# The delta rule's 64x64 inverse as two 32x32 blocks on four row strips of the array, and the next queries of latent attention in pieces

## What was changed

In the delta stage, the powers and the step from 16 to 32 are done on the two 32x32 diagonal blocks of each matrix: the four blocks of two heads lie on four strips of 32 partitions, and a product is 32 float32 matmuls of 32x32x32. The transpose of N now comes with a second set of matmuls that moves the blocks of N to their strips. The lower left block is moved by `lower_blocks`; the step from 32 to 64 is two products of that block alone (`couple`, `right_half`). Copies and additions between rounds take 256 columns in place of 512. ScalarE gets two more steps a pair, B64 and X11. In latent attention, the matmuls start when `wl` alone has come, the turning of the next queries is spread over four units on VectorE and two on ScalarE, their projections stand behind the transposes, and GpSimd scales both halves of a unit in one operation. The diff, cut to its core:

```diff
@@ latent_attention_stage @@
-            if 0 <= u and p + 1 < PAIRS and i in (2, 5):
-                return [2 * (p + 1) + (i == 5)]
+            if 0 <= u and p + 1 < PAIRS and i in (0, 4):
+                return [2 * (p + 1) + (i == 4)]
...
-            sp.dma_start(wl[:, :, :], w_lat).then_inc(lat_loaded, 16)
+            sp.dma_start(wl[:, :, :], w_lat).then_inc(wl_loaded, 16)
...
-                    for t in range(2):
-                        ins = pool.tensor_scalar(probs[u % 4][:, t, :], probs[u % 4][:, t, :], rden[u % 4][:, t:t + 1], None, ALU.mult)
-                    ins.then_inc(scaled, 1)
+                    pool.tensor_tensor(probs[u % 4][:, :, :], probs[u % 4][:, :, :], rden[u % 4][:, :, None].broadcast_to([P, 2, SEQ]),
+                                       ALU.mult).then_inc(scaled, 1)
...
-            pe.wait_ge(lat_loaded, 64)
+            pe.wait_ge(wl_loaded, 16)
...
+                turn(u - 3)
                 for n in project_slots(u):
                     project(n)
-                turn(u - 3)
...
-                for n in project_slots(u):
-                    take_plain(n)
+                for s in range(2):
+                    for n in project_slots(u - 1 - s):
+                        take_plain(n, s)
...
-                for n in project_slots(u):
-                    turn_queries(n)
+                for part in range(4):
+                    for n in project_slots(u - part):
+                        turn_queries(n, part)
@@ delta_stage @@
-        gu, sbeta, dec, decn, N, PP, PT, XT, B32, B64 = (
-            st.sb(n, [P, 2, B, CK]) for n in ("gu", "sbeta", "dec", "decn", "N", "PP", "PT", "XT", "B32", "B64"))
+        gu, sbeta, dec, decn, N = (st.sb(n, [P, 2, B, CK]) for n in ("gu", "sbeta", "dec", "decn", "N"))
+        PP, PT, X, XT, Y, B32 = (st.sb(n, [P, 2, B, CB]) for n in ("PP", "PT", "X", "XT", "Y", "B32"))
...
             def product(bank, lhs, rhs):
-                for s in range(2):
-                    for b in range(B):
-                        for h in range(2):
-                            hs = head_rows(h)
-                            ins = pe.matmul(ring[hs, bank, (s * B + b) * CK:(s * B + b + 1) * CK], lhs[hs, s, b, :],
-                                            ident[hs, :] if rhs is None else rhs[hs, s, b, :], start=True, stop=True)
+                for s, b, h in each():
+                    for k in range(2):
+                        rows = block_rows(h, k)
+                        ins = pe.matmul(blocks(bank)[rows, s, b, :], lhs[rows, s, b, :], ident[rows, :] if rhs is None else rhs[rows, s, b, :],
+                                        start=True, stop=True)
                 return ins
+            def split_blocks():
+                for s, b, h in each():
+                    for k in range(2):
+                        rows = block_rows(h, k)
+                        pe.matmul(blocks(0)[rows, s, b, :], N[rows, s, b, k * CB:(k + 1) * CB], ident[rows, :], start=True, stop=True)
+                for s, b, h in each():
+                    for k in range(2):
+                        rows = block_rows(h, k)
+                        ins = pe.matmul(blocks(1)[rows, s, b, :], ident[rows, :], N[rows, s, b, k * CB:(k + 1) * CB], start=True, stop=True)
+                return ins
+            def lower_blocks():
+                for s, b, h in each():
+                    up, low = block_rows(h, 0), block_rows(h, 1)
+                    pe.matmul(blocks(1)[low, s, b, :], N[up, s, b, CB:CK], ident[up, :], start=True, stop=True)
+            def couple():
+                for s, b, h in each():
+                    up, low = block_rows(h, 0), block_rows(h, 1)
+                    pe.matmul(blocks(0)[up, s, b, :], B64[low, s, b, :], X[low, s, b, :], start=True, stop=True)
+                    ins = pe.matmul(blocks(1)[up, s, b, :], X[up, s, b, :], ident[up, :], start=True, stop=True)
+                return ins
+            def right_half():
+                for s, b, h in each():
+                    up, low = block_rows(h, 0), block_rows(h, 1)
+                    pe.matmul(blocks(0)[up, s, b, :], XT[up, s, b, :], Y[up, s, b, :], start=True, stop=True)
+                    ins = pe.matmul(blocks(0)[low, s, b, :], ident[low, :], X[low, s, b, :], start=True, stop=True)
                 return ins
...
                 if r == 1:
-                    ins = product(0, N, None)
+                    ins = split_blocks()
...
                 if r == 5:
+                    lower_blocks()
                     ins = product(0, PT, X)
...
-                if r in (6, 8):
-                    product(0, B32 if r == 6 else B64, X)
+                if r == 6:
+                    product(0, B32, X)
                     ins = product(1, X, None)
...
+                if r == 8:
+                    dve("X7")
+                    ins = couple()
+                if r == 9:
+                    act("Y8")
+                    dve("XT8")
+                    ins = right_half()
...
+                if event == "X11":
+                    for h in range(2):
+                        up = block_rows(h, 0)
+                        ins = act.activation(inv[up, 2 * pair:2 * pair + 2, :, 0:CB], X[up, :, :, :], ACT.Copy)
...
-                if event in ("X3", "X4", "X5", "X7", "X9"):
-                    ins = dve.tensor_tensor(X, X, by_chunk(ring[:, bank, :]), ALU.add)
+                if event in ("X3", "X4", "X5", "X7"):
+                    ins = dve.tensor_tensor(X[:, :, :, :], X[:, :, :, :], blocks(bank), ALU.add)
```

More of the change, by code:

```diff
@@ L1018, in turned_keys @@
                 ins.then_inc(kpe_ready, 1)
+            pe.wait_ge(lat_loaded, 48)
             turned_keys(0)
@@ L1030, in _ @@
                     for a in range(2):
-                        ins = pe.transpose(bank[4 + 2 * a + half][:, t % 4 * P:(t % 4 + 1) * P],
+                        ins = pe.transpose(bank[turn_bank[a][half]][:, t % 4 * P:(t % 4 + 1) * P],
                                            lat[:, t, a:a + 2, :].rearrange("p a r -> p (a r)"), C.ident)
@@ L1043, in project @@
                 if n:
-                    pe.wait_ge(n_taken, n)
+                    pe.wait_ge(n_taken, 2 * n)
+                else:
+                    pe.wait_ge(latq_ready, 2)
+                    pe.wait_ge(keys_ready, 2)
                 pe.matmul(bank[7][:, :], nope[:, p * P:(p + 1) * P], latq[:, cols], start=True, stop=True).then_inc(n_ready, 1)
@@ L1049, in score @@
                     p, b, s = place(u)
-                    pe.wait_ge(pe_in, 2 * p + b // 2 + 1)
-                    pe.wait_ge(n_taken, 2 * p + b // 2 + 1)
+                    pe.wait_ge(pe_in, 2 * (2 * p + b // 2 + 1))
+                    pe.wait_ge(n_taken, 2 * (2 * p + b // 2 + 1))
                     if u >= 2:
@@ L1087, in output_weights @@
                     pe.wait_ge(out_loaded, 32)
-                    pe.wait_ge(x_taken, 2 * PAIRS)
-                    pe.wait_ge(n_taken, 2 * PAIRS)
+                    pe.wait_ge(x_taken, 4 * PAIRS)
+                    pe.wait_ge(n_taken, 4 * PAIRS)
                 if i == 3:
@@ L1108, in _ @@
             pe.wait_ge(pair_loaded, 16)
-            pe.wait_ge(latq_ready, 2)
-            pe.wait_ge(keys_ready, 2)
+            pe.wait_ge(latq_ready, 1)
+            pe.wait_ge(keys_ready, 1)
             project(0)
@@ L1129, in _ @@
             act.dma_start(wkn[:, :, :], w_kn).then_inc(nope_loaded, 16)
+            act.preload_act_table_set("natural_log_exp_and_others")
             act.wait_ge(lat_ready, 1)
@@ L1133, in _ @@
             ins.then_inc(squared, 1)
+            act.wait_ge(sums_ready, 1)
+            Chain(act, actc).link(act.activation(ls[:, :], ss[:, :], ACT.Ln))
+            act.activation(rs[:, :], ls[:, :], ACT.Exp, scale=-0.5).then_inc(rs_ready, 1)
             act.wait_ge(nope_ready, 1)
@@ L1137, in _ @@
             ins.then_inc(nope_taken, 1)
[L1138 to L1141, removed]
+            act.wait_ge(lat_loaded, 48)
             for half in range(2):
@@ L1144, in _, with take_plain @@
                 for a in range(2):
-                    ins = act.activation(latq[side[a], half * 512:(half + 1) * 512], bank[4 + 2 * a + half][side[a], :],
+                    ins = act.activation(latq[side[a], half * 512:(half + 1) * 512], bank[turn_bank[a][half]][side[a], :],
                                          ACT.Copy, scale=gn[side[a], a:a + 1])
                 ins.then_inc(latq_ready, 1)
-            def take_plain(n):
+            def take_plain(n, s):
                 p, half = n // 2, n % 2
-                cols = slice(half * 512, (half + 1) * 512)
+                rows = side[1 - s]
                 act.wait_ge(n_ready, n + 1)
@@ L1154, in take_plain @@
                     act.wait_ge(scored, 8 * (p - 1))
-                act.activation(q[p % 2][hi, 0, cols], bank[7][hi, :], ACT.Copy, scale=-0.5 * scale)
```

(136 more changed lines are left out.)

25 lines of the change are left out of this document (15 added, 10 removed).

## What the kernel has to compute

```python
A = -jnp.tril(kb @ jnp.swapaxes(k, -1, -2) * decay, -1)      # 64 x 64, strictly lower
I = jnp.eye(chunk)
T = solve_triangular(I - A, I, lower=True)                   # the inverse
u = T @ vb
w = T @ (kb * jnp.exp(g)[..., None])
...
v_new = u_i - w_i @ S
out = q_i * jnp.exp(g_i)[..., None] @ S + attn @ v_new
S = S * jnp.exp(g_last)[..., None] + k_dec^T @ v_new
```

## Baseline

| | before |
|---|---|
| time, median of 3 runs | 3172.34 us (3171.44 to 3173.74) |
| the profiled execution | 3170.21 us |
| its span | 3168.5 us |
| TensorE busy | 2663.8 us, 84% |
| VectorE busy | 1752.5 us, 55% |
| GpSimd busy | 1083.3 us, 34% |
| ScalarE busy | 982.9 us, 31% |

### Profiler output for the unedited kernel

One profiled execution on the slowest core, in us unless ns is written; L12 is line 12 of the kernel. 1 busy time (PEld: TensorE's weight loads), 2 busy tenths in 40 slices (PEclk: granted clock), 3 DMA queues, 4 the chain that ended last, 5 costly groups with the idle time before them and its releaser, 6 DMA issues. The chain is left out here.

```text
span 3168.5 us, 69502 instructions
## 1 busy us (share of the span) xinstructions
PE 2663.8 (84%) x30086; PEld 1868.5 (59%) x30086; DVE 1752.5 (55%) x2543; ACT 982.9 (31%) x2031; POOL 1083.3 (34%) x835
## 2 busy tenths in 40 slices
PE   4789936999999999999999999784177884977998
PEld 2545513677777777777777777621164554864574
DVE  2512235666656666666666665379747516445633
ACT  2221013444344444434444433200000330114641
POOL 1222202545445445435444534235402220003740
PEclk9869967999999999999999999996588977998999
DMA  1332001000000000000000000100013002321001
GB/s 44 61 102 66 0 8 36 22 28 26 12 22 29 29 29 25 19 15 29 28 29 26 28 6 22 35 0 0 10 37 80 2 5 63 116 63 45 1 1 45
DMA packets 41377, 98.64 MB, mean 31 GB/s; under 512 B 9524, under 2 KB 21310, under 8 KB 38215
## 3 DMA queue, kind: packets, MB, share of 16 engines
q1 hardware_dynamic: 38616, 86.88, 9.0%
q0 software_dynamic: 1840, 6.29, 0.7%
q10 hardware_dynamic: 640, 1.32, 0.2%
HBM read 86.70 MB, written 7.77 MB: 30 GB/s over the span
## 5 line engine op out<-in xcount | busy, mean ns | idle before, releaser
L2174 PE MATMUL delta_side<-xnT,delta_w 128*128 128x512 f32 x512 | 255.2, 623 | 9.6 <-DMA delta_cw<-in_l_conv 7.6
L2633 DVE SCALAR_TENSOR_TENSOR delta_conv<-delta_pad,delta_cw,delta_conv 128x1024 f32<-128x1024 f32 x144 | 244.8, 1700 | 0.8
L2093 POOL TENSOR_TENSOR delta_decn<-delta_dec,delta_sbeta 128x512 f32<-128x512 f32 x32 | 48.2, 1506 | 456.6 <-ACT delta_dec L2507 456.6
L427 PE MATMUL f_gu<-xnT,f_w 128*128 128x512 f32 (+1 forms) x368 | 173.5, 617 | 24.9 <-DVE f_hid L496 13.5
L2110 POOL TENSOR_TENSOR delta_kqg<-delta_kkq,delta_eg 128x512 f32<-128x512 f32 x96 | 177.6, 1878 | 0.0
L2450 ACT ACTIVATE delta_pad<-delta_side 128x512 f32<-128x512 f32 x128 | 76.5, 599 | 245.0 <-PE delta_side L2174 245.0
L996 POOL TENSOR_SCALAR mla_probs<-mla_probs,mla_rden 128x256 f32<-128x256 f32 x128 | 119.7, 954 | 87.9 <-DVE mla_rden L1267 87.8
L1439 PE MATMUL slotx_y<-slotx_w,xnT 128*128 128x256 f32 x256 | 58.3, 392 | 100.6 <-DMA slotx_w<-in_l_we 100.6
L2174 PEld LDWEIGHTS delta_side<-xnT,delta_w 128*128 128x128 f32 x512 | 88.4, 191 | 91.2 <-issue 83.3
L486 DVE SCALAR_TENSOR_TENSOR f_sig<-f_sig,f_gu 128x512 f32<-128x512 f32 (+1 forms) x46 | 31.6, 686 | 197.7 <-ACT f_sig L454 197.7
L2687 DVE TENSOR_TENSOR delta_inv<-delta_inv,delta_ring 128x512 f32<-128x512 f32 x160 | 109.2, 683 | 57.1 <-PE delta_ring L2206 57.0
(11 more groups left out here) (431 smaller groups left out, 6495.1 us busy)
## 6 DMA issues: line engine op xcount, KB each, us to landing
delta_eg<-decay_rows SPq DMA_DIRECT2D x16, 1024.0 KB, 4.8
mix_w<-in_l_w SPq DMA_DIRECT2D x16, 768.0 KB, 5.0
delta_w<-in_l_win SPq DMA_DIRECT2D x16, 512.0 KB, 3.8
mix_w<-in_l_w SPq DMA_DIRECT2D x16, 384.0 KB, 5.4
delta_wz<-in_l_win SPq DMA_DIRECT2D x16, 256.0 KB, 5.3
delta_wo<-in_l_wout SPq DMA_DIRECT2D x16, 256.0 KB, 2.6
f_weight<-combine_rows_d POOLq DMA_DIRECT2D x5, 512.0 KB, 33.3
q_rows<-p_out SPq DMA_DIRECT2D x4, 512.0 KB, 2.6
```

The source lines that it names most:

```text
L427: ins = pe.matmul(gu[s % 2][0:n, g, :], w[:, j, k, g, 0:n], C.xnT[:, k, h * 512:(h + 1) * 512], start=(k == 0), stop=(k == KD - 1))
L2174: ins = pe.matmul(side[:, h, :], w[:, k, f, :], C.xnT[:, k, half(h)], start=(k == 0), stop=(k == KD - 1))
L2633: ins = dve.scalar_tensor_tensor(out=a, in0=p[:, :, tap:tap + SEQ], scalar=cw[:, f, tap:tap + 1], in1=a, op0=ALU.mult, op1=ALU.add)
```

## On the chip

Run time went up by 3.1%.

The kernel became slower: 3271.05 us (median of 4 runs, 3255.09 to 3287.27) against 3172.06 us, a ratio of 1.031 with a 95% interval of 1.025 to 1.037. The traces are of executions of 3170.21 and 3255.09 us, the latter the fastest of its four.

The account below looks back on a forecast made before the run. The prediction took TensorE to bound the delta stage. From 3172.06 us it took 80 us, half of 160 us saved on the inverse, and about 15 us for latent attention, giving 3075 us, between 2990 and 3260.

Parts of the forecast that it names:

- TensorE bounds the stage: Delta stage: TensorE limits it, busy 1373 of 1400 us at full granted clock, with VectorE at 64%.
- the 32x32 products cost it 0.62 us in place of 0.98: Inverse in the delta stage: each product drops to 0.62 us, saving 5 us a pair, 160 us over 32 pairs.
- Half of that is credited: Delta stage: only 80 us of the 160 us saving counted, for far shorter passes and less work to hide the chain.
- the chain product, copy, product: Rounds of the inverse: this sequence has less work to hide behind, one of two reasons for crediting only 80 us.
- Passes cannot start closer than 30 ns: Inverse on TensorE: 992 passes take 30 us a pair, 15 more than before, kernel about 3640 us; slower overall 0.28.
- the rival: Strongest way to a slower end: inverse passes start no closer than 30 ns, kernel about 3640 us; slower overall 0.28.
- Latent attention gives 15 us: Latent attention: starting on one load of four and losing less of TensorE's 1.5 us waits per eight units saves about 15 us.

## Afterwards

### Why the prediction was wrong

I forecast 3075 us (2990 to 3260), faster; it took 3271 us. The main cause is the supply of instructions to TensorE in the delta stage: 148 us of idle time in which TensorE had run out of instructions, where there was 0.2 us before. All 102 gaps ended 1.2 to 1.6 us after a packet of 256 instructions had come. With the same columns through the same four strips in an eighth of the matmuls, one of 256 columns for eight of 32, that idle time was gone and the kernel took 3003.82 us (it leaves out seven of eight products in value); with as many matmuls, but weights of 8 columns, it stayed at 3257.85 us.

- *TensorE bounds the stage, and the 32x32 products cost it 0.62 us in place of 0.98, 160 us in all.* Right, and close in size. A product takes 0.55 us. An estimate from the busy times: if 1 us at the lower clock counts as half, TensorE's work fell from 1490 to 1342 us, by 148 us.
- *Half of that is credited, because the passes are short and the chain product, copy, product shows.* This is the step that failed: it took 80 us off for these two, and put the supply of instructions at nothing. The chain was not what took the saving back, as TensorE's waits for VectorE's and ScalarE's steps of the inverse sum to 11 us, nor were the passes too short, at 0.55 us a product. The supply of instructions took it back and more: idle time rose by 157 us, 148 of them in which TensorE waited for nothing but instructions, and the lower clock, by the same estimate, cost another 96 us (214 us busy at the lower level against 23). The sum, -148 + 157 + 96, is the 105 us by which the stage grew. The 96 us, and the 148 us with them, are rather too high: the small passes start 14.6 ns apart at the lower level and 8.9 ns at the upper, which is 1.6 times and not twice.
- *Passes cannot start closer than 30 ns: slower, 3640 us.* I gave this way a fair chance and mis-told its mechanism. Within a product, passes start 8.9 ns apart on average at full clock. But 128 passes, a weight load and a matmul each, are 256 instructions, and a block of so many came each 3.8 us in the stretch where TensorE ran dry: 30 ns a pass, only there, and that this is the 30 ns of the rival is chance. Over the whole stage the blocks came 5.4 us apart in the mean and 3.3 us at the closest: where wide matmuls with few instructions stood between, the next one had come in time, and so the loss was 100 us and not 470. I counted passes and columns, and never instructions, though the page of the kernel before had them: 226 packets on the instruction queue.
- *Latent attention gives 15 us.* Right in kind, a little small: that half alone is worth about 25 us (3152.83 us against 3177.68 on the same chip). In the traces some 6 us are the earlier start, and from there to the end of the scores it takes 16 us less: TensorE's waits for ScalarE's probabilities fell from 11.7 to 1.1 us.

That the lower clock follows from the idle time is what the runs suggest, and not what one of them isolates: 36 of its 47 falls in the stage came within 8 us of such gaps of 1 us or more in sum, and it was 0.97 without them and 0.92 with them, but 0.85 in a run with somewhat less idle time whose matmuls moved 8 columns.

### What to carry to other kernels

Count the instructions of a burst beside its columns: splitting matmuls into smaller tiles that run side by side makes TensorE faster per column and hungrier per microsecond. Here 256 instructions came 3.3 us apart at the closest, and dense 32x32 passes use them up in 1.1 us; TensorE ran dry where no long matmuls stood between. Before such a split, look for what can be said in fewer instructions (one weight load with many columns, as with an identity). Spreading the small products between the large ones may help too; no run here tried it. An idle time put down to "issue", breaking off inside a group of equal matmuls, is the sign.

### What the runs showed of the hardware

- Instructions come in packets of 16.4 KB, 256 of them here, and TensorE restarted 1.2 to 1.6 us after a packet's end, 1.4 us in the median of the 102 gaps. The shortest spacing of packets in the delta stage was 3.3 us. The Trainium skill ("Runtime: NRT & Kernel Launch", "Instruction fetch mechanics") has blocks of 16 KiB, 256 instructions, which agrees; it also calls the crossing of a block mostly hidden. The trace of the kernel before agrees, with 0.2 us of gaps, and that of the change disagrees, with 148 us.
- Float32 passes of 32x32x32 on four strips start 8.9 ns apart on average at full clock, and 8.6 ns with 8 moving columns or 8.4 ns with 8 columns of weights: neither size sets this spacing. The Trainium skill ("TensorE: Matmul & The Clock Gate", "Wait — 56ns, not 53.3ns?") gives 25 ns as the least distance of two starts; across strips the trace does not bear that out.
- Moving fewer columns in as many matmuls went with a lower clock: 0.85 in the delta stage with 8 columns, 0.92 with 32, and over the whole launch 0.84 to 0.86 in four executions against 0.88 to 0.89 in four. Why, no run here shows.
